# A tail with the clip on emptying PSUM, another order of Tanh quarters and sums, and one group of GpSimd's products behind the last running sums

### Which function is being tuned?

```python
x = x + attn(xn) + ffn(xn)

def ffn(x, phi_w, phi_b, expert_w, expert_b):       # n = 64 experts, p = 32 slots each
    logits = (einsum('tzd,ed->tze', x, phi_w) + phi_b).reshape(t, z, n, p)
    D = softmax(logits, axis=3)                     # dispatch, over the slots
    C = softmax(logits, axis=2)                     # combine, over the experts
    X_tilde = einsum('tznp,tzd->npd', D, x)
    X_tilde = clip(X_tilde, -33000.0, 65000.0)
    mu = mean(X_tilde, axis=-1); var = mean(square(X_tilde - mu), axis=-1)
    X_tilde = tanh((X_tilde - mu) * rsqrt(var + 1e-5))
    Y_tilde = einsum('npd,ndH->npH', X_tilde, expert_w) + expert_b[:, None, :]
    return einsum('tznp,npH->tzH', C, Y_tilde)
```

### Which lines change?

In the main loop VectorE no longer makes `slot_sum` and `slot_inverse` of tile 30; both stand behind xhat now, with the last `take_wo`, ahead of tile 31's sums. In the tail TensorE transposes `xt_acc` unclipped, and issues the last `times_wo` behind these transposes; VectorE clips while it moves each quarter from PSUM to `xslot`, and ScalarE's copies are gone. ScalarE runs a Tanh on one column behind the root. The quarters go through Tanh, transposes, expert products and the y stage as 2, 3, 0, 1. GpSimd makes one group of products in the tail instead of two, and waits with it for the last sum in `c_run`; group 1 is made in the combine block and is shared with VectorE. Buffers 2 and 3 of `c_back` lie in the dispatch banks of odd tiles and the logit banks of even tiles, and SP loads them in the main block: buffer 2 after the last dispatch product, buffer 3 after the stores and running sums of tile 30. The stores of tile 30's last two banks stand behind the load of buffer 2, those of tile 31 behind that of buffer 3.

```diff
-        free_banks = [..., ps_t[:, 0, :]]
+        free_banks = [..., ps_t[:, 1, :]]
+        warm = sb("warm", [P, 1])
+        QUARTERS = (2, 3, 0, 1)
# SP
+            sp.wait_ge(xt_mm, 4 * NTT)
+            load_weights(sp, env, 2)
-            for n in range(4 * NTT - 6, 4 * NTT):
+            for n in range(4 * NTT - 6, 4 * LAST):
                 store_weights(n // 4, n % 4)
+            for j in range(4):
+                sp.wait_ge(c_stored[0][j], 16 * (NTT // 2))
+            sp.wait_ge(c_bank, 3 * LAST)
+            load_weights(sp, env, 3)
+            for j in range(4):
+                store_weights(LAST, j)
# TensorE
-                if v == NV + 3:
-                    times_wo(NU - 1, NG - 1, WO_BANK)
             for c in range(NQ):
-                pe.wait_ge(clip_done, c + 1)
+                pe.wait_ge(xt_out, 4 * LAST + c + 1)
...
                 mm.then_inc(xs_mm, 1)
+            times_wo(NU - 1, NG - 1, WO_BANK)
-            for c in range(NQ):
-                pe.wait_ge(th, c + 1)
+            for n, c in enumerate(QUARTERS):
+                pe.wait_ge(th, n + 1)
# ScalarE
-            for c in range(NQ):
-                act.wait_ge(xs_mm, c + 1)
-                nc.scalar.activation(xslot[:, 4 * c:4 * c + 4, :], free_banks[c], ACT.Copy).then_inc(xs_out, 1)
             act.wait_ge(ln2, 1)
             nc.scalar.activation(root[:], var[:], ACT.Sqrt).then_inc(root_done, 1)
+            nc.scalar.activation(warm[:], var[:, 0:1], ACT.Tanh)
             act.wait_ge(ln2, 7)
-            for c in range(NQ):
+            for c in QUARTERS:
# VectorE
                 if j == 3:
-                    if it < ITER + 1:
+                    if it < ITER:
                         slot_sum(it - 2)
-                if j == 0:
+                if j == 0 and it < ITER + 1:
                     slot_inverse(it - 3)
...
-            take_wo(NU - 1, WO_BANK)
-            for c in range(NQ):
-                dve.wait_ge(xt_out, 4 * LAST + c + 1)
-                part = xt_acc[:, c * BK:(c + 1) * BK]
-                nc.vector.tensor_scalar(part, part, -33000.0, 65000.0, ALU.max, ALU.min).then_inc(clip_done, 1)
-            for t in range(NST):
-                if t % 4 == 0:
-                    dve.wait_ge(xs_out, t // 4 + 1)
-                nc.vector.bn_stats(stats[:, t, :], xslot[:, t, :])
+            for c in range(NQ + 1):
+                if c < NQ:
+                    dve.wait_ge(xs_mm, c + 1)
+                    nc.vector.tensor_scalar(xslot[:, 4 * c:4 * c + 4, :],
+                                            free_banks[c].rearrange("p (t d) -> p t d", t=4), -33000.0, 65000.0,
+                                            ALU.max, ALU.min).then_inc(xs_out, 1)
+                if c > 0:
+                    dve.wait_ge(xs_out, c)
+                    for t in range(4 * c - 4, 4 * c):
+                        nc.vector.bn_stats(stats[:, t, :], xslot[:, t, :])
...
+            take_wo(NU - 1, WO_BANK)
+            slot_sum(LAST - 1)
             for j in range(1, 4):
                 dve.wait_ge(c_exp, 4 * LAST + j + 1)
+                dve.wait_ge(c_sum, LAST)
...
+            slot_inverse(LAST - 1)
             slot_sum(LAST)
# GpSimd, end of main_phase
-            for c in range(2):
-                pool.wait_ge(env["c_back_in"][c], 16)
-                for i in range(4):
-                    ins = normalise(nc.gpsimd, env, c, i)
-                ins.then_inc(env["by_pool"], 1)
+            pool.wait_ge(c_bank, 3 * NTT)
+            pool.wait_ge(env["c_back_in"][0], 16)
+            for i in range(4):
+                ins = normalise(nc.gpsimd, env, 0, i)
+            ins.then_inc(env["by_pool"], 1)
# combine_phase
-            return 2 <= c < NG_ and c % 4 > 0
+            return c < NG_ and c % 4 > 0
-            for n in range(2, NB_):
-                load_weights(sp, env, n)
-            for c in range(2, NG_):
+            for c in range(1, NG_):
# build
+        env["c_back"] += [buf.rearrange("p (t n) -> p t n", t=4) for buf in (disp[:, NS_:2 * NS_], logit[:, 0:NS_])]
-        env["c_back"] += [sb(f"c_back{q}", [P, 4, BK])[:] for q in range(2, 4)]
```

More of the change, by code:

```diff
@@ L377, in main_phase @@
         ps_tu, ps_s, ps_t, ps_o = psum("ps_tu", 2), psum("ps_s", 3), psum("ps_t", 2), psum("ps_o", 1)
-        free_banks = [ps_s[:, 0, :], ps_s[:, 1, :], ps_s[:, 2, :], ps_t[:, 0, :]]
+        free_banks = [ps_s[:, 0, :], ps_s[:, 1, :], ps_s[:, 2, :], ps_t[:, 1, :]]
         xs_in, fx_in, bias_in = env["xs_in"], env["fx_in"], env["bias_in"]
@@ L396, in main_phase @@
             sem(n) for n in ("m_bank", "m_done", "c_sub", "c_exp", "c_bank", "c_sum", "c_inv"))
-        clip_done, xs_mm, xs_out, ln2, root_done, xhat, th = (
-            sem(n) for n in ("clip_done", "xs_mm", "xs_out", "ln2", "root_done", "xhat", "th"))
+        xs_mm, xs_out, ln2, root_done, xhat, th = (
+            sem(n) for n in ("xs_mm", "xs_out", "ln2", "root_done", "xhat", "th"))
         xh_mm, xh_out, y_mm, y_out, y_hi = (sem(n) for n in ("xh_mm", "xh_out", "y_mm", "y_out", "y_hi"))
@@ L690, in _ @@
             pe.wait_ge(env["ew_in"], 16 * (NE // EW))
-            for c in range(NQ):
-                pe.wait_ge(xh_out, c + 1)
+            for n, c in enumerate(QUARTERS):
+                pe.wait_ge(xh_out, n + 1)
                 for t in range(4 * c, 4 * c + 4):
@@ L797, in _ @@
                     ins.then_inc(th, 1)
-            for c in range(NQ):
-                act.wait_ge(xh_mm, c + 1)
+            for n, c in enumerate(QUARTERS):
+                act.wait_ge(xh_mm, n + 1)
                 nc.scalar.activation(xhT[:, c * BK:(c + 1) * BK], free_banks[c], ACT.Copy).then_inc(xh_out, 1)
-            for c in range(NQ):
-                act.wait_ge(y_out, c + 1)
+            for n, c in enumerate(QUARTERS):
+                act.wait_ge(y_out, n + 1)
                 part = slice(4 * c, 4 * c + 4)
@@ L1001, in _ @@
             eb, y_t = env["eb"], env["y_t"]
-            for c in range(NQ + 1):
-                if c < NQ:
-                    dve.wait_ge(y_mm, c + 1)
+            for n in range(NQ + 1):
+                if n < NQ:
+                    c = QUARTERS[n]
+                    dve.wait_ge(y_mm, n + 1)
                     part = slice(4 * c, 4 * c + 4)
@@ L1007, in _ @@
                                             eb[:, part, :], ALU.add).then_inc(y_out, 1)
-                if c > 0:
-                    dve.wait_ge(y_hi, c)
-                    part = slice(4 * c - 4, 4 * c)
+                if n > 0:
+                    c = QUARTERS[n - 1]
+                    dve.wait_ge(y_hi, n)
+                    part = slice(4 * c, 4 * c + 4)
                     nc.vector.tensor_tensor(y_t[1][:, part, :], eb[:, part, :], f32(y_t[0][:, part, :]), ALU.subtract)
```

### What does the profiler show before the change?

One profiled execution on the slowest core, in us unless ns is written; L12 is line 12 of the kernel. 1 busy time (PEld: TensorE's weight loads), 2 busy tenths in 40 slices (PEclk: granted clock), 3 DMA queues, 4 the chain that ended last, 5 costly groups with the idle time before them and its releaser, 6 DMA issues. The chain is left out here.

```text
span 1330.0 us, 29570 instructions
## 1 busy us (share of the span) xinstructions
PE 1264.6 (95%) x9136; PEld 991.6 (75%) x9136; DVE 1156.9 (87%) x3632; ACT 1064.1 (80%) x3221; POOL 1098.1 (83%) x848
## 2 busy tenths in 40 slices
PE   2999999999999999999999999999999999489998
PEld 2777777777777777777777777777777777278887
DVE  7688999889988998899889988998899888877876
ACT  4788888898888888888888888888888888455554
POOL 1478888888888888888888888888888888859985
PEclk9999999999999999999999999999999999789999
DMA  6111122112211121122111221121111117357783
GB/s 174 50 57 71 70 75 72 71 70 82 72 70 70 59 72 70 71 75 78 67 69 70 82 72 70 71 82 64 64 62 67 69 70 214 96 198 247 248 266 119
DMA packets 105980, 126.31 MB, mean 95 GB/s; under 512 B 20192, under 2 KB 56032, under 8 KB 105696
## 3 DMA queue, kind: packets, MB, share of 16 engines
q1 hardware_dynamic: 102160, 122.97, 27.3%
q10 hardware_dynamic: 3664, 1.44, 0.5%
HBM read 48.89 MB, written 35.65 MB: 64 GB/s over the span
## 5 line engine op out<-in xcount | busy, mean ns | idle before, releaser
L722 ACT ACTIVATE e<-e,neg_max 128x256 f32<-128x256 f32 (+1 forms) x1024 | 451.5, 442 | 58.4 <-DVE neg_max L819 57.7
L819 DVE CUSTOM_DVE_ANT_0 e<-ps_s,mask 128x256 f32<-128x256 f32 (+1 forms) x1024 | 294.1, 351 | 66.9 <-PE ps_s L563 66.9
L1024 POOL TENSOR_TENSOR disp<-logit,gmax 128x512 f32<-128x512 f32 x128 | 134.4, 1050 | 190.8 <-DVE gmax L861 190.8
L1032 POOL TENSOR_TENSOR e<-e,inv 128x1024 f32<-128x1024 f32 x128 | 285.8, 2233 | 0.0
L563 PEld LDWEIGHTS ps_s<-qk 64*128 64x128 f32 x2048 | 172.9, 186 | 49.7 <-issue 45.2
L563 PE MATMUL ps_s<-qk 64*128 64x256 f32 (+1 forms) x2048 | 203.2, 337 | 0.0
L722 ACT ACTIVATION_READ_ACCUMULATOR e<-e,neg_max 128x1 f32 x1024 | 191.4, 187 | 0.0
L546 PEld LDWEIGHTS ps_t<-ident,e 128*128 128x128 f32 x1024 | 119.9, 141 | 68.6 <-issue 64.9
L1060 POOL TENSOR_TENSOR logit<-logit,m_all 128x512 f32<-128x512 f32 x128 | 165.0, 1289 | 0.0
L736 ACT ACTIVATE qk<-ps_t 128x512 f32<-128x512 f32 x126 | 75.3, 598 | 82.2 <-PE ps_t L80 77.1
L607 PE MATMUL ps_o<-pT,v_sb 128*64 128x256 f32 x1024 | 138.8, 392 | 0.0
(11 more groups left out here) (158 smaller groups left out, 3286.9 us busy)
## 6 DMA issues: line engine op xcount, KB each, us to landing
xs<-xT SPq DMA_DIRECT2D x128, 256.0 KB, 2.4
c_scratch<-logit SPq DMA_DIRECT2D x128, 256.0 KB, 2.0
xT<-c_scratch SPq DMA_DIRECT2D x16, 1024.0 KB, 5.5
c_back<-c_scratch SPq DMA_DIRECT2D x16, 1024.0 KB, 5.9
fx<-xT SPq DMA_DIRECT2D x64, 64.0 KB, 1.9
fxn<-xn SPq DMA_DIRECT2D x32, 64.0 KB, 1.9
xT<-in_L_ffn_expert_w SPq DMA_DIRECT2D x4, 512.0 KB, 6.7
xn<-in_L_ffn_expert_w SPq DMA_DIRECT2D x4, 512.0 KB, 7.1
```

The costliest lines, as they stand in the source:

```text
L722: ins = nc.scalar.activation(dst, dst, ACT.Exp, bias=neg_max[:, q, c:c + 1], scale=-1.0, accum_out=total[:, q, c:c + 1])
L819: nc.vector.tensor_tensor_reduce(out=dst, in0=part, in1=here, scale=-1.0, scalar=HIGHEST, op0=ALU.add, op1=ALU.min, accum_out=neg_max[:, q ...
L1024: nc.gpsimd.tensor_tensor(by_expert(bank_of(disp, t, jj)), by_expert(bank_of(logit, t, jj)), gmax[:, jj, :].unsqueeze(2).to_broadcast([P, ...
L1032: nc.gpsimd.tensor_tensor(e1[q][:], e1[q][:], inv[:, q, G:2 * G].unsqueeze(2) .to_broadcast([P, G, S]), ALU.mult).then_inc(norm_done, 1)
```

### How long did it take before?

| | |
|---|---|
| median of 3 runs (lowest to highest) | 1335.62 us (1334.39 to 1339.07) |
| the profiled execution | 1331.79 us |
| its span, first to last instruction | 1330.0 us |
| busy: PE, DVE, ACT, POOL | 95%, 87%, 80%, 83% |

### Faster or slower?

New time over old: 0.9932, so faster.

The changed kernel takes 1325.38 us (median of 5 runs, 1324.36 to 1328.63) where the kernel before takes 1335.51 on the same chip (5 runs): a ratio of 0.9932, 95% interval 0.9913 to 0.9951. On the 1335.62 us of the table in front that is 9.1 us, between 6.5 and 11.6. A second sample gave 1324.87 us, ratio 0.9924 (0.9909 to 0.9938), 10.2 us.

What follows compares the result with a forecast made beforehand. Only the tail counted: a serial chain on VectorE, then a combine phase that TensorE fills. Starting that phase 7.8 us earlier, less 1.3 lost there, gave -6.5: 1335.62 to 1329.1 us, range 1327.5 to 1331.5, widened to 1326.0 to 1333.5.

Steps and rivals of the forecast that it cites:

- the main case: The forecast itself: a shorter tail, the combine phase starting 7.8 us earlier, 1.3 given back; chance 0.73.
- the forecast's own range: Range of the measured time for the forecast alone: 1327.5 to 1331.5 us.
- the wider one: Range with the low-clock case and the scatter of three runs added: 1326.0 to 1333.5 us.
- Clips on emptying PSUM: VectorE's four clips from PSUM, 0.60 us from start to start: 2.4 us instead of 5.74, 3.3 less.
- X: Start of tile 31's third slot addition on VectorE, where the changed code begins; a mark for comparing profiles.
- T0: Start of the first xhat on VectorE: forecast at 1152.3 us, 7.8 earlier than before.
- ScalarE's table: Rival: table switches cost more than their rows, delaying the first xhat and Tanh; gain 3.8 us, 1331.8; chance 0.03.
- T0 to S: From the first xhat to the combine phase's first transpose: forecast 14.4 us, against 14.44 before.
- The rival with the clock: TensorE's clock stays low through the expert products; gain only 3.4 us, 1332.2; chance 0.16.
- Start of the combine phase: TensorE waits 0.7 us for group 1 and its clock may rise later: loss taken as 1.3 us, bounds 0.4 to 2.5.
- still at S + 5.7: TensorE's clock rising 5.7 us after the combine phase's first transpose, as before; then 0.4 us lost.
- Not slower: Answers the rival that GpSimd paces the combine phase: at 23.4 us a period 36 us more, 1365; chance 0.05.

Runs made afterwards that it cites:

- the two clip experiments: Changed kernel with the clip back in SBUF and ScalarE's copies back: 1330.66 us; changed kernel with four unused SBUF clips behind xhat: 1324.83 us.
- the runs with one limit taken away: Changed kernel with unused transposes keeping TensorE busy: 1326.02 us; with group 0 and three parts of group 1 made by GpSimd ahead of the combine phase: 1327.35 us.
- the run meant to explain it: Changed kernel with groups 0 and 1 made in GpSimd's tail and a wait for VectorE's var step ahead of group 1: 1328.85 us, one run.
- two groups early: Changed kernel with GpSimd making groups 0 and 1 whole in the tail, without the wait for the last running sum: 1330.35 us, ratio 0.9959.

### Why was the prediction right, and where a term was off?

The forecast was 1329.1 us, from a gain of 6.5; the ratio gives 1326.5. The direction and the order of the terms held, and the main case came about; the size was 2.6 us short: 1.0 below the forecast's own range and inside the wider one. The gain's bounds of 4 to 8 us were passed, with 8.16 by the stages and 9.1 by the ratio. The stages hold 1.66 of the missing 2.6; the rest is the difference of 9.1 and 8.16 that isn't placed.

*Clips on emptying PSUM: right.* 0.60 from start to start, the first at X + 1.20. That contention made the SBUF clip slow, which the prediction read from the overlap of rows 3 and 4, is shown by the two clip experiments together: 0.42 us in quiet, 1.25 on average beside GpSimd. The estimate from the Trainium skill ("VectorE: DVE Perf Modes", section "Why PSUM operands drop a tier") would have the edit 1.2 us dearer; undoing it cost 5.1. But the reason that the prediction gives for the gain, quicker clips, is only part of it: with the sums out of the way, ScalarE's copies behind the last Exp would have been the next limit, and by the estimate above the larger part of the 4.63 at T0 is theirs. The prediction set the Exp as a floor only for the root, with the copies gone.

*T0: right to 0.1 us* (X + 10.12; 1152.3 against X = 1142.09 was X + 10.2). Its two parts, the statistics' length and ScalarE's table, met within half a microsecond as foretold, and GpSimd's silence gave the small steps 0.48 us and more.

*T0 to S: right within 0.4.* The first expert quarter reached VectorE at T0 + 8.00 (7.8 foretold) and VectorE was free at T0 + 7.26 (7.3). The 8.00 come near by two errors that partly cancel: the transposes ended at T0 + 6.18 instead of 6.55, and the quarter took 1.89 us from its start to VectorE instead of 1.22. The y stage, 6.09 to its last reciprocal, was 0.19 longer than taken. The rival with the clock came in part, for one quarter: that quarter took 1.75 us where 1.05 was meant, so the clock rose inside it and not ahead of it.

*Start of the combine phase: the mis-sized term.* Foretold was a loss of 1.3 us; measured was a gain of 0.62, an error of 1.9 that makes up most of the shortfall. The wait for group 1 was there (0.83, foretold 0.7). The time at low clock was not: 3.0 us from S against 5.7, so that the first three products with y ended at S + 5.57 after S' + 5.78 before, although they started later. Of the 0.62, 0.29 stands at the second product (S + 5.76 against S' + 6.05). Another 0.27 comes in two places where TensorE in the kernel before stood still for GpSimd's products of groups 2 and 4 (0.10 and 0.17 us) and in the changed kernel does not. The prediction saw GpSimd further ahead there and gave it no value in the sum; no run undoes the early loads, so what they bring alone isn't shown. The step that was off is the clock: the prediction bounded it from one side only, by "still at S + 5.7" or later. Earlier was not in it. Over the profiles with a pause ahead of S the low clock lasted 2.7 to 6.0 us, and S to end of the same kernel stayed within 0.03 us, since the wait for group 1 caps what an earlier rise can bring, as the runs with one limit taken away show.

*Not slower:* GpSimd doesn't pace the combine phase (18.46 us per pair). *ScalarE's table:* no cost beyond its rows; Tanh's warm-up starts 0.01 us after the load. The drain that the Trainium skill gives ("ScalarE: Activation LUTs", section "What ACT_TABLE_LOAD costs") isn't seen here either.

*Not in the sum:* the 1.66 us by which the main loop was later in the profiled execution. The same instruction order gives an X that varies by 3 us. The main phase's first product came at 33.92 us in the changed kernel and 33.81 before, the first slot addition at 76.15 and 74.04: the difference is there more than 1000 us ahead of the first changed instruction, and what makes it isn't known.

### What carries over to other kernels?

Price a VectorE instruction by what GpSimd does beside it: a train of GpSimd products belongs away from the chain of small steps that everything waits for, and an operation that can go with an evacuation of PSUM there can cost less than its quicker form in SBUF, the more so when it saves a copy on an engine whose queue is the next limit. A gain on one engine is worth only what the next limit passes on (2.4 us on ScalarE became 1.5 at VectorE and 0.8 at S). Parts of a change that each free the same chain don't add up, and where two limits stand at one place, here the data and the clock at the start of a phase, removing one alone shows nothing. Compare profiles from a mark just ahead of the change, not by span: here the span agreed with the forecast because two errors cancelled.

### What did the runs show of the hardware that was not expected?

A 128x16 tensor_scalar of VectorE that takes 0.17 us in quiet took 1.00, 1.25 and once 8.33 us beside GpSimd's products and additions. The Trainium skill ("SBUF — State Buffer", section "Terms", the entry on the shared port pair) says that whoever holds the pair holds it for a whole instruction while the other blocks. Waits of about one product (some 1.23 us) agree with that; 8.33 us, through nearly seven products in a row, goes beyond it, and the run meant to explain it didn't.

The 1.2 GHz level after a pause lasted between 2.7 and 6.0 us from S, with nearly the same work: 3.0 and 2.7 in two profiles of one kernel, 5.0 and 6.0 in two of its variants. I found no row ahead of S that tells which it will be; the length of the pause doesn't: it was 3.4 us both in the kernel before, where the low level then lasted 5.8 us, and with two groups early, where it lasted 3.4.
